# Attention's maxima products and the order of its first and last stretch

### What is the reference?

```python
x = x + L0_xattn(layernorm(x), ctx)          # energies, softmax, product
x = x + L0_ffn(layernorm(x))                 # 512 -> 2048 -> 512, gelu, router
# third stage
q = rope((layernorm(x) @ Wq).reshape(b, n, 32, 16))
k, v = split(ctx @ Wkv);  k = rope(k)
logits = einsum('bqhd,bkhd->bhqk', q, k) / 4
attn = einsum('bhqk,bkhd->bqhd', softmax(logits), v)
x = x + attn.reshape(b, n, 512) @ Wout + bout
# fourth stage: weights rounded to -1, 0, 1 times their mean size
x = x + layernorm(x) @ ternary(weight).T + bias
```

### Which lines change?

M becomes an event of one head: one product over all 128 rows of the query stack (the other head's rows are zero) into one bank, with one maximum. START, the step of a unit and the end have a new order, and HOT takes its count and place from the list: 4, 4, 2 and 4 unused products in START, 6 near the end as before. The unused products of START write the banks of QP 0 and X3T 1 once those have been read.

```diff
-    order = [("M", v, 0), ("QK", u, 0), ("QK", u, 1), ("AV", u - 1, 0), ("M", v, 1), ("QK", u, 2), ("QK", u, 3)] + FILL_MID.get(u, [])
+    order = [("M", v, 0), ("QK", u, 0), ("M", v, 1), ("QK", u, 1), ("AV", u - 1, 0), ("M", v, 2), ("QK", u, 2), ("M", v, 3), ("QK", u, 3)]
+    order += FILL_MID.get(u, [])
...
-FILL_MID = {13: [("TW", 0, n) for n in range(KF)], 14: [("TW", 0, n) for n in range(KF, 2 * KF)], 15: [("OA", 0, 0)]}
+FILL_MID = {13: [("TW", 0, n) for n in range(KF)], 14: [("TW", 0, n) for n in range(KF, 2 * KF)], 15: [("OA", 0, 0), ("LM", 0, 0)]}
...
-        15: [("T", 1, 0), ("LM", 0, 0)]}
+        15: [("T", 1, 0), ("LN", 3, 0)]}
...
-START = [("LV", 2, 1), ("S", 0, 0), ("M", 0, 0), ("S", 1, 0), ("TA", 0, 0), ("AZ", 0, 0), ("LN", 2, 1), ("M", 0, 1)]
-START += [("M", 1, 0), ("X3T", 1, 0), ("S", 2, 0), ("TA", 0, 1), ("M", 1, 1), ("RO", 0, -1), ("S", 3, 0), ("TA", 0, 2), ("QP", 1, 0), ("X3R", 1, 0)]
-START += [("M", 2, 0), ("TA", 0, 3), ("QP", 1, 1), ("M", 2, 1), ("RO", 1, -1), ("S", 4, 0), ("QP", 1, 2)]
+START = [("LV", 2, 1), ("S", 0, 0), ("HOT", 0, 4), ("M", 0, 0), ("S", 1, 0), ("M", 0, 1), ("LN", 2, 1), ("M", 0, 2), ("TA", 0, 0), ("HOT", 0, 4),
+         ("M", 0, 3), ("HOT", 0, 2), ("M", 1, 0), ("X3T", 1, 0), ("AZ", 0, 0), ("M", 1, 1), ("S", 2, 0), ("QP", 1, 0), ("RO", 0, -1), ("X3R", 1, 0)]
+START += [("M", 1, 2), ("QP", 1, 1), ("M", 1, 3), ("S", 3, 0), ("TA", 0, 1), ("M", 2, 0), ("QP", 1, 2), ("M", 2, 1), ("TA", 0, 2), ("RO", 1, -1),
+          ("M", 2, 2), ("S", 4, 0), ("M", 2, 3), ("HOT", 1, 4), ("TA", 0, 3)]
 STEPS = [e for u in range(UNITS) for e in attention_step(u)]
-STEPS += [("AV", UNITS - 1, 0), ("LN", 3, 0), ("OP", 1, 0), ("RO", -1, UNITS - 1), ("OP", 1, 1), ("OP", 1, 2), ("X4T", 0, 0), ("T", 1, 1),
-          ("X4R", 0, 0), ("OP", 1, 3), ("OA", 1, 0), ("LM", 1, 0), ("LN", 3, 1), ("FF", 0, 0), ("FF", 0, 1), ("HOT", 0, 0),
+STEPS += [("AV", UNITS - 1, 0), ("X4T", 0, 0), ("RO", -1, UNITS - 1), ("OP", 1, 0), ("T", 1, 1), ("X4R", 0, 0), ("OP", 1, 1), ("OP", 1, 2),
+          ("OP", 1, 3), ("OA", 1, 0), ("LM", 1, 0), ("LN", 3, 1), ("FF", 0, 0), ("FF", 0, 1), ("HOT", 2, 6),
...
-            order += [(kind, (u, h), 5 + (4 * u + h) % MAX_BANKS) for h in (2 * n, 2 * n + 1)]
+            order.append((kind, (u, n), 5 + (4 * u + n) % MAX_BANKS))
...
-                    for h in (2 * n, 2 * n + 1):
-                        wait_bank(pe, "M", (u, h))
-                    for h in range(2):
-                        rows = slice(64 * h, 64 * h + 64)
-                        pe.matmul(bank[PLAN["M", (u, 2 * n + h)][0]], qst[rows, u % RING, n, h, :], kst[rows, 2 * q + n, :],
-                                  start=True, stop=True).then_inc(filled("M", (u, 2 * n + h)), 1)
+                    pe.matmul(wait_bank(pe, "M", (u, n)), qst[:, u % RING, n // 2, n % 2, :], kst[:, 2 * q + n // 2, :],
+                              start=True, stop=True).then_inc(filled("M", (u, n)), 1)
...
-                    for _ in range(KEEP_UP):
-                        pe.matmul(bank[PLAN["T", (1, 1)][0]], kst[:, 0, 0:P], kst[:, 0, :], start=True, stop=True)
+                    if i == 0:
+                        wait_read(pe, "KT", 0)
+                        wait_read(pe, "QP", 0)
+                    elif i == 1:
+                        wait_read(pe, "X3T", 1)
+                    b = PLAN[(("QP", 0), ("X3T", 1), ("T", (1, 1)))[i]][0]
+                    for _ in range(k):
+                        pe.matmul(bank[b], kst[:, 0, 0:P], kst[:, 0, :], start=True, stop=True)
```

More of the change, by code:

```diff
@@ L54 @@
 WARM_UP = 18
-KEEP_UP = 6
 SM_IDENT, SM_B1 = 0, P
@@ L1027, in _ @@
                 if kind == "M":
-                    for h in (2 * n, 2 * n + 1):
-                        dve.tensor_reduce(nmx[:, u, h:h + 1], group(dve, "M", (u, h)), AX.X, ALU.max,
-                                          negate=True).then_inc(emptied("M", (u, h)), 1)
+                    dve.tensor_reduce(nmx[:, u, n:n + 1], group(dve, "M", (u, n)), AX.X, ALU.max,
+                                      negate=True).then_inc(emptied("M", (u, n)), 1)
                 elif kind == "LV":
```

### Where does the old version spend its time?

One profiled execution on the slowest core, in us unless ns is written; L12 is line 12 of the kernel. 1 busy time (PEld: TensorE's weight loads), 2 busy tenths in 40 slices (PEclk: granted clock), 3 DMA queues, 4 the chain that ended last, 5 costly groups with the idle time before them and its releaser, 6 DMA issues.

```text
span 186.8 us, 3838 instructions; the slowest of 8 cores (182.7 to 186.8 us)
## 1 busy us (share of the span) xinstructions
PE 171.1 (92%) x1378; PEld 134.8 (72%) x1378; DVE 135.1 (72%) x246; ACT 120.0 (64%) x244; POOL 89.2 (48%) x164
## 2 busy tenths in 40 slices
PE   7989799959999998999986699999999999998884
PEld 6566488759998986998763445776777777786663
DVE  0899857899389559893427946887888888884572
ACT  3345891535694999995814634888788787766210
POOL 3176661899997214142108755577777710000330
PEclk9999969988999999999999756999999999999999
DMA  5999700890416600600063000000000000000002
GB/s 107 318 259 339 288 4 0 265 407 2 154 75 225 226 0 0 225 4 4 0 225 112 0 1 1 4 1 7 1 4 7 3 1 5 5 3 0 4 26 86
DMA packets 4210, 15.85 MB, mean 85 GB/s; under 512 B 480, under 2 KB 1248, under 8 KB 2784
## 3 DMA queue, kind: packets, MB, share of 16 engines
q1 hardware_dynamic: 4192, 15.62, 25.2%
HBM read 15.02 MB, written 0.52 MB: 83 GB/s over the span
## 4 chain that ended last, share of the span: by engine, by line
PE 56%; POOL 14%; DVE 13%; ACT 11%; issue 3%; DMA 2%; SPq 0%; POOLq 0%; DVEq 0%; ACTq 0%
PE banks L381 21%; PE banks L610 12%; PE banks L621 9%; PE banks L587 7%; POOL kr L1130 4%; POOL rbuf L1122 4%; POOL kr L1127 3%; ACT w2h L700 3%; DMA small_sb<-in_small 2%; PE banks L491 2%; POOL x L1201 2%; DVE stats L886 2%; ACT kst L747 1%; DVE ident_r L883 1%; PE banks L437 1%
## 5 line engine op out<-in xcount | busy, mean ns | idle before, releaser
L1029 DVE TENSOR_REDUCE nmx<-banks 128x1 f32<-128x512 f32 x64 | 41.1, 684 | 10.9 <-PE banks L587 10.8
L825 ACT ACTIVATE wt<-banks 128x512 f32<-128x512 f32 x64 | 34.8, 596 | 10.3 <-PE banks L610 9.6
L610 PE MATMUL banks<-qst,kst 128*128 128x256 f32 x128 | 24.4, 311 | 0.0
L610 PEld LDWEIGHTS banks<-qst,kst 128*128 128x128 f32 x128 | 18.0, 189 | 7.7 <-issue 3.6
L381 PE MATMUL banks<-x2h,w1h 128*128 128x256 f32 x64 | 18.9, 295 | 1.9 <-DVE x2l L908 1.9
L587 PE MATMUL banks<-kst,qst 64*128 64x512 f32 x64 | 17.2, 532 | 3.1 <-DVE nmx L1029 1.8
L1097 POOL TENSOR_TENSOR rstd<-veps,small_sb 128x1 f32<-128x1 f32 x8 | 4.7, 587 | 29.5 <-DVE veps L894 29.5
L381 PE MATMUL banks<-x2h,w1l 128*128 128x256 f32 x64 | 18.7, 292 | 0.0
L381 PE MATMUL banks<-x2l,w1h 128*128 128x256 f32 x64 | 18.6, 291 | 0.0
L621 PE MATMUL banks<-wt,va 128*17 128x128 f32 x512 | 17.1, 274 | 0.6 <-ACT wt L825 0.6
L1136 POOL TENSOR_TENSOR kstg<-kr,kstg 128x256 fp32r<-128x256 f32 x8 | 7.9, 987 | 19.0 <-ACT kstg L756 19.0
(11 more groups left out here) (178 smaller groups left out, 428.6 us busy)
## 6 DMA issues: line engine op xcount, KB each, us to landing
w1r<-in_w SPq DMA_DIRECT2D x4, 1024.0 KB, 12.9
w2r<-in_w SPq DMA_DIRECT2D x4, 1024.0 KB, 8.0
wkv<-in_wkv SPq DMA_DIRECT2D x2, 512.0 KB, 7.4
w1r<-in_l_wq SPq DMA_DIRECT2D x1, 1024.0 KB, 4.8
w2r<-in_l_wout SPq DMA_DIRECT2D x1, 1024.0 KB, 5.5
w2r<-in_l_wt SPq DMA_DIRECT2D x1, 1024.0 KB, 4.9
ct<-in_ctx SPq DMA_DIRECT2D x2, 256.0 KB, 4.7
x<-in_x SPq DMA_DIRECT2D x1, 512.0 KB, 6.5
```

The costliest lines, as they stand in the source:

```text
L610: mm = pe.matmul(bank[number % SCORE_BANKS][:, pr * 2 * P:(pr + 1) * 2 * P], kst[:, 2 * q + pr, cols(n)], qst[:, u % RING, pr].rearrange(" ...
L825: act.activation(wt[:, number % WT_RING, :], bank[number % SCORE_BANKS], ACT.Exp, scale=float(HD) ** -0.5).then_inc(exp_done, 1)
L1029: dve.tensor_reduce(nmx[:, u, h:h + 1], group(dve, "M", (u, h)), AX.X, ALU.max, negate=True).then_inc(emptied("M", (u, h)), 1)
```

### How fast was the old version?

| what | value |
|---|---|
| time of three runs | 188.56, 189.93, 194.98 us |
| profiled execution | 188.59 us; span of the slowest core 186.8 us |
| spans of the cores | 182.7 to 186.8 us |
| mean granted TensorE clock | 0.954 to 0.972 |
| busy shares of the slowest core | PE 92%, DVE 72%, ACT 64%, POOL 48% |
| chain of waits by engine | PE 56%, POOL 14%, DVE 13%, ACT 11% |

### What happened to the run time?

Run time went down by 3.1%.

The changed kernel takes 183.5 us (median of four runs, 182.74 to 184.25) against 189.66 us before, a ratio of 0.9694 with a 95% interval of 0.9615 to 0.9772: faster. The profiled execution took 184.15 us, the span of its slowest core, now core 3, is 182.3 us, and the cores' mean granted clock is 0.978 to 1.000 instead of 0.954 to 0.972.

What follows compares the result with a forecast made beforehand. Before the first score product, TensorE was taken to bound the kernel through its clock. A gain of 4.2 us there and 0.6 us at the end summed to 4.8 us off about 189.2 us: 184.4 us, range 182.0 to 188.4.

Steps and rivals of the forecast that it cites:

- The clock bounds the beginning: Before the first score product: TensorE's granted clock is 0.53 for 10.8 us; at high clock score products start 4.2 us sooner.
- The unused products hold the clock: In the beginning: 14 unused products, 3.4 us in all, go in; if the clock stays high, score products start 4.2 us sooner.
- Only the last four unused products cost time: In the beginning: ten of 14 fall where TensorE waited anyway; the last four add about 1.0 us to the path.
- No change in the steady part: In the steady part: maxima products keep their columns and TensorE has no idle time to win; no change expected.
- The end: Two output products now stand between the last transpose and the product that waited 0.74 us for its copy; 0.6 us gained.
- The way to slower: In the beginning: clock not held, eight or so unused products add 3.8 us; kernel 192.4 us; slower by over 2%: 0.08.

### Why was the prediction right in its time and in part wrong in its reasons?

The forecast was 184.4 us, faster; measured were 183.5 us against 189.66, a ratio of 0.969. The main cause of the outcome is the form of the maxima products: one product over 128 rows for each head, waiting for one bank, in place of pairs that wait for two of three. Put alone into the kernel before, it gave a ratio of 0.979 (0.969 to 0.988) and shortened the stretch ahead of the first score product from 15.60 to 11.37 us on the median core, because the clock no longer fell to 1.2 GHz there on seven of eight cores. By stages the changed kernel lost 6.47 us where 4.8 were forecast; nearly all of the difference is the steady part, the stretch from the first score product to the last value products, for which the forecast had nothing.

- **The clock bounds the beginning: right.** Before, all eight cores were granted the half clock in that stretch; on core 1 TensorE had waited 0.92, 0.66 and 1.16 us before. With the change none was. The forecast of 4.2 us met 4.11 measured, and that the sizes agree is in part luck: the unused products, which the forecast held to be the cause, brought 2.75 us when put alone into the kernel before, and the other 1.36 came from the single products and the new orders. The Trainium skill ("TensorE: Matmul & The Clock Gate", section "A second HAM failure mode: psum-queue depth-cycling") describes short stalls between product groups that cycle through PSUM banks as a way to lose the clock. The waits for banks here (1.82 us on core 1 before, 0.90 with the single products alone, where the clock held on seven of eight cores) are in line with it, but no run here shows that they alone cause the fall.
- **The unused products hold the clock, and the whole gain of this stretch hangs on them: the first step that failed.** They can hold it: alone in the kernel before, they brought the stretch to 12.85 us at full clock. But they weren't needed. With them taken out of the changed kernel it took 183.46 us, the stretch 10.49 us, and the clock fell on one core of eight, which cost that core 1.04 us. With the old order of the beginning as well and nothing unused in it, 11.12 us, and it fell on none. I had put the whole gain on the most visible part of the diff and read "one product, one bank" as neutral.
- **Only the last four unused products cost time, about 1.0 us: right in size** (the stretch takes 11.49 us with all 14 and 10.49 with none; six in 1.55 us are 0.26 us each, not the 0.24 of the forecast), but 0.64 us of it is not lost, as the steady part is then shorter by that: 54.64 against 55.28 us.
- **No change in the steady part, because the maxima products keep their columns and TensorE has no idle time to win: wrong, the second step that failed.** It gained 1.70 us (56.34 to 54.64). They don't keep their time: two products on different 64 rows had run side by side, 0.50 us for the pair, and that overlap was given up. In return no pause is left where 64 rows meet 128: the next weights had been loaded after 0.25 us in which TensorE's weight loading stood idle. With full rows in the old order this balances (56.34 us with the products alone). With the new order, maxima and score products in turn, part of the weight loads hides under the maxima products, and attention over one tile and four heads falls from 3.54 to 3.40 us. The new order with 64-row products is far worse, 71.19 us for the steady part, as no two are side by side any more and each pays the pause. The Trainium skill ("TensorEngine Tiling (Array Packing)", section "Key Properties") says that a change of tiling mode drains TensorE. The pause of 0.25 us from 64 to 128 rows here agrees.
- **The end: 0.6 us forecast, 0.66 measured.** From the last value products on, the kernels with the new end take 12.28 or 12.29 us, those with the old one 12.95 or 12.96; the wait of 0.74 us for the last transpose's copy is gone, and one of 0.27 us for VectorE's layer norm has come.
- **The way to slower**, that the unused products fail to hold the clock, did not come about: the clock fell on no core in that stretch of the changed kernel's profile.

What stays open: whether the single products hold the clock by their shorter waits (0.90 instead of 1.82 us) or by keeping TensorE busy longer, since they no longer overlap in pairs (2.96 instead of 2.14 us up to the sixth of them, in stretches of nearly equal length, 4.79 and 4.88 us). No run separates the two. The one core that lost its clock without unused products, in each of two kernels, also says that they may buy safety; how often, one profile each can't tell.

### What carries over to other kernels?

Where the granted clock drops, look first at what made TensorE wait before it, and try products that each wait for one bank; unused products are the second means, and should be tried with and without. Products on half the rows were no loss here only as pairs side by side, and the full rows alone gained nothing over them (56.34 us both ways); singly, next to full-row products, each cost a pause. Put products with many columns between those that are limited by their weight loads, and try the form and the order together, since here neither alone helped the steady part.

### What did the runs show of the hardware?

- Two products on different halves of the rows took 0.50 us together, the time of one, and their two weight loads 0.18 us together.
- From a 64-row product to the 128-row products behind it, 0.25 us passed in which no weights were loaded. With the 64 maxima products taken singly on 64 rows among full-row products, the kernel took 203.01 us.
- Four 128x128 weight loads in a row took 0.72 us, and the products of 256 columns behind them went at nearly that pace, 0.19 us each.
- Under the same program the clock fell on one core and held on the seven others, in two kernels; the fall cost that core 1.0 and 2.1 us.
